# Second cross-attention of a six-part network: tensor work ordered by tile of four batches instead of by batch

### What is the reference?

```python
def _L1_xattn_ref(queries, keys, values, mask, W_Q, W_K, W_V, W_O):
    DK = DV = 64
    b, skv, _ = keys.shape
    sq = queries.shape[1]
    Q = (queries @ W_Q).reshape(b, sq, H, DK)
    K = (keys @ W_K).reshape(b, skv, H, DK)
    V = (values @ W_V).reshape(b, skv, H, DV)
    scores = jnp.einsum('bqhd,bkhd->bhqk', Q, K)
    scores = jnp.where(mask == 0, -jnp.inf, scores)
    probs = jax.nn.softmax(scores / DK ** 0.5, axis=-1)
    attn = jnp.einsum('bhqk,bkhd->bqhd', probs, V).reshape(b, sq, H * DV)
    return attn @ W_O

x = x + _L0_xattn_ref(_layernorm(x), ctx_1024, ctx_1024, ...)
x = x + _L0_attn_ref(_layernorm(x), ...)
x = x + _L0_ffn_ref(_layernorm(x), ...)
x = x + _L1_xattn_ref(_layernorm(x), ctx_1024, ctx_1024, mask, W_Q, W_K, W_V, W_O)   # here
x = x + _L1_attn_ref(_layernorm(x), ...)
x = x + _L1_ffn_ref(_layernorm(x), ...)
```

### What was edited?

TensorE now goes by tiles: the scores of four batches in a run, then the output product of the tile two back, the last key's product, the four quarters of the next tile's queries, and then the values of four batches in a run (the last batch of the tile before and the first three of this one). The eight PSUM banks are two sets of four; each batch's scores or values take a whole set, and the sets change places from tile to tile. VectorE takes the maxima of four batches, then the probabilities of the first, the output addition, and the probabilities of the other three; ScalarE likewise. The masked scores are written straight to PR, which with PT now has four buffers instead of two; SM is gone. The loads of cT and C are issued four batches at a time. Each engine's work per tile is the same. Loops, loads and GpSimd are left out of the diff, and so are empty lines.

```diff
-        C = sb("c_C", [P, NV, NKB, D])
+        C = sb("c_C", [P, BPT, NKB, D])
         cT = sb("c_cT", [D, NC_, SK])
         QP = sb("c_QP", [D, 2, BPT, H, SQ])
-        SM = sb("c_SM", [P, 2, 4, SK])
-        PR = sb("c_PR", [P, 2, 4, SK])
-        mx, nmx, den, rden = (sb(n, [P, 2, 4]) for n in ("c_mx", "c_nmx", "c_den", "c_rden"))
-        PT = sb("c_PT", [P, 2, NKB, 4, SQ])
+        PR = sb("c_PR", [P, BPT, 4, SK])
+        mx, nmx, den, rden = (sb(n, [P, BPT, 4]) for n in ("c_mx", "c_nmx", "c_den", "c_rden"))
+        PT = sb("c_PT", [P, BPT, NKB, 4, SQ])
         OT = sb("c_OT", [D, 2, H, BPT, SQ])
...
-        b_s = [psum(f"c_bs{i}") for i in range(4)]
-        b_o = psum("c_bo", (P, 4, 512))
+        bank = [psum(f"c_b{i}", (P, 4, 512)) for i in range(2)]
+        b_s = [bank[0][:, i, :] for i in range(4)]
...
+            def queries(tile, c, banks):
                 for i in range(4):
-                    last = nc.tensor.matmul(b_o[:, i, P:2 * P], A[:, 4 * c + i, :],
+                    last = nc.tensor.matmul(banks[:, c, i * P:(i + 1) * P], A[:, 4 * c + i, :],
                                             sh.XNT[:, ds(tile * P, P)], start=True, stop=True)
                 last.then_inc(q_ps, 1)
-            def scores(s):
-                g, r = s.g, s.r
-                pe.wait_ge(ct_in[r], 16 * (s.eights(0) + 1))
-                wait(pe, last_cp, g + 1)
-                if r % 4 == 0:
-                    wait(pe, q_ev, 4 * (s.tile + 1))
+            def scores(s, b, banks):
+                t, buf = s.g, BPT * s.r + b
+                pe.wait_ge(ct_in[buf], 16 * (s.twos + 1))
+                wait(pe, last_cp, BPT * t + b + 1)
+                if b == 0:
+                    wait(pe, q_ev, 4 * (t + 1))
+                if b < 2:
+                    wait(pe, o_ev, BPT * (t - 1) + b + 2)
                 for hg in range(4):
-                    wait(pe, s_mx, 4 * (g - 1) + hg + 1)
-                    if hg == 0 and r % 4 == 3:
-                        wait(pe, y_ev, s.fours(-7) + 1)
-                    if hg == 3 and r % 4 == 2:
-                        wait(pe, l_ev, s.fours(-6) + 1)
-                    nc.tensor.matmul(b_s[hg][:, 0:SK], QP[:, r // 4 % 2, r % 4, 4 * hg:4 * hg + 4, :], cT[:, r, :],
+                    if b > 1:
+                        wait(pe, s_mx, 16 * t + 4 * (b - 2) + hg + 1)
+                    nc.tensor.matmul(banks[:, hg, 0:SK], QP[:, s.r, b, 4 * hg:4 * hg + 4, :], cT[:, buf, :],
                                      start=True, stop=True).then_inc(s_ps, 1)
-            def values(s):
-                g, buf = s.g, (s.r - 2) % NV
-                pe.wait_ge(c_in[buf], 64 * (s.fours(-2) + 1))
-                wait(pe, t_ok, 4 * (g - 1))
-                wait(pe, o_ev, g - 2)
-                wait(pe, q_ev, g + 5 if s.on(-5) else B)
+            def values(s, g, b, rounds, banks):
+                pe.wait_ge(c_in[b], 64 * rounds)
+                wait(pe, t_ok, 4 * g + 4)
                 pe.sem_inc(taken_values, 1)
                 for kb in range(NKB):
                     for h in range(4):
                         rows = slice(32 * h, 32 * h + 32)
-                        last = nc.tensor.matmul(b_o[:, h, 0:P], C[rows, buf, kb, :], PT[rows, s.r % 2, kb, :, :],
+                        last = nc.tensor.matmul(banks[:, h, 0:P], C[rows, b, kb, :], PT[rows, b, kb, :, :],
                                                 start=(kb == 0), stop=(kb == NKB - 1), tile_position=(32 * h, 0))
                 last.then_inc(av_ps, 1)
             def step(s):
-                g, r = s.g, s.r
+                t, par = s.g, s.r
+                first, second = bank[par], bank[1 - par]
                 if s.on(0):
-                    scores(s)
-                if r % 4 == 2 and s.on(6):
-                    t, tp = s.fours(-6), (r - 6) // 4 % 2
-                    wait(pe, o_ev, 4 * t + 4)
-                    wait(pe, l_ev, t + 1)
-                    pe.wait_ge(vb_in[tp], 16 * (s.eights(-6) + 1))
+                    scores(s, 0, first)
+                    scores(s, 1, second)
+                    scores(s, 2, first)
+                    scores(s, 3, second)
+                if s.on(2):
+                    wait(pe, o_ev, BPT * (t - 1) if s.on(0) else min(BPT * (t - 1) + 3, B))
+                    wait(pe, l_ev, t - 1)
+                    pe.wait_ge(vb_in[par], 16 * s.twos)
                     if s.on(0):
-                        wait(pe, s_mx, 4 * g + 1)
+                        wait(pe, s_mx, 16 * t + 13)
                     for h in range(H):
-                        nc.tensor.matmul(b_s[0][:, SPARE:SPARE + D], OT[:, tp, h, :, :], BH[:, h, :],
+                        nc.tensor.matmul(second[:, 0, 0:D], OT[:, par, h, :, :], BH[:, h, :],
                                          start=(h == 0), stop=False)
-                    nc.tensor.matmul(b_s[0][:, SPARE:SPARE + D], LT[:, :, :], VB[:, tp, :], start=False, stop=True
+                    nc.tensor.matmul(second[:, 0, 0:D], LT[:, :, :], VB[:, par, :], start=False, stop=True
                                      ).then_inc(y_ps, 1)
-                if s.on(-5):
-                    queries(s.fours(5), (r + 1) % 4, g - 2)
-                if r % 4 == 1 and s.on(5):
-                    wait(pe, x_ok, 4 * s.fours(-5) + 4)
+                if s.on(1):
+                    wait(pe, x_ok, BPT * t)
                     if s.on(0):
-                        wait(pe, s_mx, 4 * g + 4)
-                    nc.tensor.matmul(b_s[3][:, SPARE:SPARE + SQ], XL[:, (r - 5) // 4 % 2, :, :, :],
+                        wait(pe, s_mx, 16 * t + 14)
+                    nc.tensor.matmul(second[:, 1, 0:SQ], XL[:, 1 - par, :, :, :],
                                      sh.fold[:, :], start=True, stop=True).then_inc(l_ps, 1)
-                if s.on(2):
-                    values(s)
+                if s.on(-1):
+                    for c in range(4):
+                        wait(pe, s_mx, 16 * t + 8 + c + 1)
+                        pe.sem_inc(taken_queries, 1)
+                        queries(t + 1, c, first)
+                if s.on(1):
+                    wait(pe, y_ev, t - 1)
+                    wait(pe, l_ev, t)
+                    if s.on(0):
+                        wait(pe, s_mx, 16 * t + 16)
+                    values(s, BPT * t - 1, 3, t, second)
+                if s.on(0):
+                    wait(pe, q_ev, 4 * (t + 2) if s.on(-1) else 4 * NT)
+                    values(s, BPT * t, 0, t + 1, first)
+                    wait(pe, o_ev, BPT * t)
+                    values(s, BPT * t + 1, 1, t + 1, second)
+                    wait(pe, o_ev, BPT * t + 1)
+                    values(s, BPT * t + 2, 2, t + 1, first)
             pe.wait_ge(vb0_ok, 1)
-            for c in range(5):
-                queries(c // 4, c % 4, 0)
-            run(pe, step, 3)
+            for c in range(4):
+                queries(0, c, bank[1])
+            run(pe, step, 2)
         @block.scalar
         def _(act):
             nc.scalar.activation(warm[:, :], sh.ident[:, 0:1], ACT.Exp)
-            def queries(tile, par, c):
+            def queries(tile, par, c, banks):
                 wait(act, q_ps, 4 * tile + c + 1)
-                wait(act, s_ps, 16 * (tile - 1))
                 nc.scalar.activation(QP[:, par, :, 4 * c:4 * c + 4, :].rearrange("p b h q -> p h b q"),
-                                     b_o[:, :, P:2 * P].rearrange("p h (b q) -> p h b q", b=BPT), ACT.Copy
+                                     banks[:, c, :].rearrange("p (h b q) -> p h b q", h=4, b=BPT), ACT.Copy
                                      ).then_inc(q_ev, 1)
+            def exps(s, b):
+                wait(act, s_nmx, BPT * s.g + b + 1)
+                for hg in range(4):
+                    nc.scalar.activation(PR[:, b, hg, :], PR[:, b, hg, :], ACT.Exp, bias=nmx[:, b, hg:hg + 1],
+                                         scale=SCALE, accum_out=den[:, b, hg:hg + 1]).then_inc(e_ok, 1)
+            def outputs(g, b, par, banks):
+                wait(act, av_ps, g + 1)
+                nc.scalar.activation(OT[:, par, :, b, :].rearrange("p (a h) q -> p h a q", h=4),
+                                     banks[:, :, 0:P].rearrange("p h (a q) -> p h a q", a=4), ACT.Copy
+                                     ).then_inc(o_ev, 1)
             def step(s):
-                g, r = s.g, s.r
-                par = r % 2
+                t, par = s.g, s.r
+                first, second = bank[par], bank[1 - par]
+                if s.on(0):
+                    for b in range(BPT):
+                        exps(s, b)
+                if s.on(-1):
+                    for c in range(4):
+                        queries(t + 1, 1 - par, c, first)
                 if s.on(1):
-                    wait(act, s_nmx, g)
-                    wait(act, t_ok, 4 * (g - 2))
-                    wait(act, x_ok, g - 2)
-                    for hg in range(4):
```

(173 more changed lines are left out.)

4 lines of the change are left out of this document (1 added, 3 removed).

### What did one profiled run look like?

The page is one execution under the profiler, slowest core; times in us unless marked ns, Lnnn a source line. Parts: engine busy times, 40 slices in busy tenths (PEclk is TensorE's granted clock), DMA queues, the critical chain, the costliest instruction groups (busy, mean ns, idle before and its releaser), DMA issues. The chain is left out here.

```text
span 2568.7 us, 80109 instructions
## 1 busy us (share of the span) xinstructions
PE 2161.9 (84%) x26048; PEld 1663.7 (65%) x26087; DVE 1665.2 (65%) x5552; ACT 1426.2 (56%) x3655; POOL 460.5 (18%) x1109
## 2 busy tenths in 40 slices
PE   5999999988749997999999999997556025499998
PEld 3788887867636665899999999996135014344444
DVE  4777777777654443787778777877999888610110
ACT  4888888876612223455555555554777557532221
POOL 2555555533223320000000000000000030000000
PEclk9999999999869998999999999999888555799999
DMA  3222222210100002444444444442000000100001
GB/s 87 83 78 77 76 76 76 78 37 1 27 0 0 0 0 75 106 123 113 111 111 123 113 112 111 120 114 84 0 0 0 0 2 3 47 1 0 0 0 33
DMA packets 257634, 140.91 MB, mean 55 GB/s; under 512 B 40176, under 2 KB 255616, under 8 KB 257152
## 3 DMA queue, kind: packets, MB, share of 16 engines
q1 hardware_dynamic: 257536, 139.61, 20.7%
HBM read 118.57 MB, written 20.97 MB: 54 GB/s over the span
## 5 line engine op out<-in xcount | busy, mean ns | idle before, releaser
L1089 DVE CUSTOM_DVE_ANT_0 c_SM<-c_bs,c_MB 128x257 f32<-128x257 f32 x512 | 206.4, 419 | 102.4 <-PE c_bs L992 101.7
L1066 ACT ACTIVATE c_OT<-c_bo 128x512 f32<-128x512 f32 x128 | 76.5, 597 | 352.0 <-PE c_bo L1005 352.0
L1005 PE MATMUL c_bo<-c_PT,c_C 32*128 32x128 f32 x8192 | 264.5, 276 | 2.4 <-DVE c_PT L1104 1.5
L992 PE MATMUL c_bs<-c_cT,c_QP 128*128 128x257 f32 x1024 | 256.4, 393 | 0.0
L684 ACT ACTIVATE a_PR<-a_SM,a_nmx 128x257 f32<-128x257 f32 x512 | 253.3, 499 | 4.0 <-POOL a_XL L459 3.6
L1060 ACT ACTIVATE c_PR<-c_SM,c_nmx 128x257 f32<-128x257 f32 x512 | 253.4, 505 | 0.0
L1005 PEld LDWEIGHTS c_bo<-c_PT,c_C 32*128 32x128 f32 x8192 | 240.3, 186 | 16.1 <-issue 3.9
L731 DVE CUSTOM_DVE_ANT_0 a_SM<-a_bs,a_MB 128x257 f32<-128x257 f32 x512 | 187.9, 423 | 61.2 <-PE a_bs L552 42.8
L992 PEld LDWEIGHTS c_bs<-c_cT,c_QP 128*128 128x128 f32 x1024 | 183.8, 190 | 36.8
L1104 DVE STREAM_TRANSPOSE c_PT<-c_PR 128x256 f32<-128x256 f32 x512 | 181.2, 411 | 0.0
L957 POOL TENSOR_TENSOR c_XL<-quarter,c_PR 128x16 f32<-128x16 f32 x128 | 27.7, 217 | 702.5 <-DVE c_PR L1099 702.5
(11 more groups left out here) (487 smaller groups left out, 4898.1 us busy)
## 6 DMA issues: line engine op xcount, KB each, us to landing
c_C<-in_ctx_dram SPq DMA_DIRECT2D x512, 128.0 KB, 2.8
a_C<-in_ctx_dram SPq DMA_DIRECT2D x128, 128.0 KB, 2.1
ctxT_dram<-a_cT SPq DMA_DIRECT2D x128, 128.0 KB, 1.8
c_cT<-ctxT_dram SPq DMA_DIRECT2D x128, 128.0 KB, 2.5
a_MK<-in_mask_Bx1xSxS_bk_dram SPq DMA_DIRECT2D x128, 32.1 KB, 1.9
X<-in_x_dram SPq DMA_DIRECT2D x4, 512.0 KB, 6.2
g_h<-in_L_ffn_h_w_dram SPq DMA_DIRECT2D x2, 1024.0 KB, 8.4
out_dram<-X SPq DMA_DIRECT2D x1, 2048.0 KB, 8.7
```

The lines of the kernel that those rows point to most:

```text
L992: nc.tensor.matmul(b_s[hg][:, 0:SK], QP[:, r // 4 % 2, r % 4, 4 * hg:4 * hg + 4, :], cT[:, r, :], start=True, stop=True).then_inc(s_ps, 1)
L1005: last = nc.tensor.matmul(b_o[:, h, 0:P], C[rows, buf, kb, :], PT[rows, s.r % 2, kb, :, :], start=(kb == 0), stop=(kb == NKB - 1), tile_po ...
L1089: nc.vector.tensor_tensor_reduce(SM[:, par, hg, :], b_s[hg][:, 0:SK], MB[:, :], 1.0, NEG1, ALU.add, ALU.max, mx[:, par, hg:hg + 1]).then_i ...
```

### How fast was the old version?

| what | us |
|---|---|
| median of 3 runs | 2575.49 |
| profiled execution, its own time | 2570.44 |
| its span in the trace | 2568.7 |
| PE busy, whole span | 2161.9 (84%) |
| DVE busy, whole span | 1665.2 (65%) |
| ACT busy, whole span | 1426.2 (56%) |
| L992 scores, PE, 1024 passes | 256.4 |
| L1005 values, PE, 8192 passes | 264.5 |
| L976 queries, PE, 1024 passes | 140.1 |
| L1021 output product, PE, 1024 passes | 119.6 |

### Faster or slower?

Change in run time: -1.3%.

The changed kernel takes 2540.28 us (median of 4 runs, 2539.85 to 2541.38) where the kernel before took 2575.32 in the same comparison: 35.0 us less, a ratio of 0.987 with a 95% interval of 0.9858 to 0.9882. The profiled execution has a span of 2538.9 us.

A forecast was written before the change was run, and what follows sets the result against it. The prediction took TensorE to bound the changed stage. From 2575.5 us it took 44 us for fewer round trips between full array and strips and added 2 us for slower first tiles: about 2533 us, range 2520 to 2560.

The forecast's parts named there:

- TensorE bounds the stage and no pass is taken away: Changed stage: TensorE busy 670 of 670 us at granted clock 1.00; a tile keeps its 356 passes and takes 23.3 us.
- The time lies at the switches, 0.46 us a round trip: TensorE between full array and 32-row strips: 0.46 us lost a batch, three fewer trips save 1.4 us a tile, 44 us.
- the steady step of strip passes: The 64 value passes of a batch: 0.027 us a step after taking 0.10 off for the long first record, all 1.73 us.
- Every wait of TensorE is met at least 0.5 us early: New order laid out with old durations: no wait holds TensorE; the tightest is the evacuation of values two batches back.
- VectorE's total, 79% busy: VectorE in the changed stage: 79% of 23.3 is 18.4 us a tile, under the 21.9 us a tile would then take.
- The first tiles cost 2 us: Start of the stage: the first tiles fill the pipeline more slowly, adding some 2 us.
- VectorE's chain in series with TensorE: Rival, coarser order: waits of 2 us a tile outweigh the gain, about 2595 us; slower by over 0.2% had chance 0.10.

### Why was the prediction right in direction and a little high in size?

The forecast was 2533 us within 2520 to 2560, by a saving of 42 us; the kernel takes 2540.28, 35.0 less than 2575.32. It is faster because TensorE, which was busy all of the time in the second cross-attention, now goes from the full array to 32-row strips and back once per tile of four batches instead of four times. Four steps carried the forecast.

**TensorE bounds the stage and no pass is taken away: right.** It was busy 670 of 670 us; after, 645.87 of 650, at the same granted clock of 1.00, and a steady tile fell from 23.28 to 22.45 us with the same 356 passes.

**The time lies at the switches, 0.46 us a round trip: the mechanism was right, the size too large.** The forecast took the steps inside a run of one kind from the rows of before, added them up to 4.35 us a batch where 4.81 pass, and put the rest down to one trip from the full array to the strips and back. A two-pass full-array product put between batches of values cost 0.55 us each time in either kernel (2643.43 against 2573.45 us in the old order with 128 of them, tiles of 24.10 against 22.45 us with three of them in the new). Put among queries, where the array is full anyway, it cost 0.20 to 0.22, and on one strip between the same values 0.22. What the switch adds is therefore 0.33 to 0.35 us, and three fewer a tile are worth 1.0 to 1.05, not 1.4. The term was mis-sized through the steady step of strip passes. It was read as 0.027 us from a run of 64 after taking 0.10 off for a long first record. Runs of other lengths show that nothing had to be taken off: 32 passes (the old order with its values split in two) span 1.17 us, 64 span 2.07, 192 span 5.64 and 256 span 7.43, so further passes take (2.07 - 1.17) / 32 = 0.0281, (5.64 - 2.07) / 128 = 0.0279 and (7.43 - 5.64) / 64 = 0.0280. With 0.028 the 64 passes are 1.79 us and not 1.73, the forecast's own sum gives 4.41 instead of 4.35, and a trip is worth 0.40 us and not 0.46. That is 1.2 us a tile, and 1.18 is what lies between the old tiles and those without the wait told next (23.28 - 22.10). The inserted products put the trip a little lower, at 0.35; they price it as a difference of two breaks, and the 0.05 between the two ways is open. The Trainium skill, page TensorEngine Tiling (Array Packing), section Tiling Modes, says that changing the tiling mode drains the engine, while another tile of the same mode does not. The trace agrees in kind, 0.55 us with a change of mode against 0.22 without; the page has no price.

**Every wait of TensorE is met at least 0.5 us early: wrong.** The output product follows the scores and needs the thirteenth of sixteen maxima. VectorE starts its first one 0.90 us after the scores start and needs 1.83 to 2.18 us a batch where scores need 1.76, so it came late in every steady tile: the output product started 0.38 us later than the scores would have let it in one kind of tile and 0.11 in the other (14 idle times of 0.22 us on the matmul side, 13.6 us in 28 on the weight loads), and tiles alternate between 22.60 and 22.30 us. With half of the queries put between scores and output product the wait is gone, tiles take 22.08 to 22.12 us and the kernel 2531.59. So this step hid 0.35 us a tile, 8.7 us in all by the clock; without it the kernel ends within 2 us of the forecast. That nearness is partly luck: a trip counted 0.06 us too dear, 6 us over 96 trips, is made up by edges that gave 6 us where 2 were to be lost. VectorE's total, 79% busy, gave no warning: a total under the bound does not say that each product of the chain comes in time for one consumer in the middle of the tile.

**The first tiles cost 2 us: wrong in sign.** The edges gave about 6 us, mainly at the start: the first scores start 6.45 us after the first queries and not 12.9. Each quarter of the queries has its own bank now, where each had waited 0.69 us for the copy of the one before: 2.0 us. One quarter fewer goes ahead: 1.86 us, moved and not saved. And the granted clock went from 0.50 (1.2 GHz) to 1.00 (2.4 GHz) at about 1024.0 us, with TensorE at work without a gap, where before it did so at about 1034.7: 2.6 us. No run separates the clock from the waits. The forecast had neither the waits nor the clock.

Together: 26 us in the steady tiles and 6 at the edges, 32.0 in the stage by the trace, 35.0 by the clock. The last 3 are not placed: the profiled execution of the old kernel was 5 us below its own median, the stages behind this one took 782.6 us in it against 785.2 in the new one's profile, and in three later comparisons the old kernel's median was 2573.45, 2573.37 and 2574.14 us, so that 1 to 2 us of the 35.0 are scatter between comparisons. The gain of queries and scores in runs was not separated from that of values in a run; since every run of one kind ends in the same switches, the experiments price the switch and not the kinds. The new sets of banks, the four buffers and the loads issued by four came with the new order and were not tested alone; three trips put back into the new kernel cost 1.06 us of the 1.18 that a tile gains without the wait, which leaves them about 0.1 us in a steady tile. The rival, VectorE's chain in series with TensorE for 2 us a tile, did not come about, only the 0.35 us of it that the output product met.

### What carries over to other kernels?

When TensorE is busy all the time and works partly on the full array and partly on row strips, count the changes between the two and multiply by what a short run shows against a long one; here each round trip was worth 0.35 to 0.40 us at a granted clock of 1.00, and gathering four batches took 35 us out of 2575. Take the steady step from the longest run at hand, or from two lengths, and not from one short run less a guess for its start. When a stage starts at the lower clock, gaps in its first work are worth a look: here the granted clock rose 10 us sooner after the first queries when they ran without gaps, though no run tested that alone. When work is gathered into coarse runs, look up for each run which result of another engine it needs first and put work without that need in between: moving two quarters of the queries ahead of the output product gave another 8.7 us, and taking such a filler away (values between queries and the reuse of their bank) cost 43 together with one more round trip.

### What did the runs show of the hardware?

- A round trip between the full 128-row array and 32-row strips costs TensorE 0.33 to 0.35 us beyond what any break costs, by tiles; by clock 37.0 us over 96, 0.39, of which 1.3 us are a stretch at the lower granted clock. It does not depend on waits standing there: the products that force it carry none.
- A two-pass product of 32 columns is not nearly free: 0.20 to 0.22 us each, whether full among full ones or on one strip among strips.
- Strip passes of 128 columns go at 0.028 us each, four strips together, at a granted clock of 1.00; runs of 32, 64, 192 and 256 passes span 1.17, 2.07, 5.64 and 7.43 us.
- At the start of the stage the granted clock was 0.50, and eight passes of queries took 2.07 us where they take 1.05 at 1.00. It rose to 1.00 at about 1024.0 us where TensorE had run without a gap since 1020.14, and at about 1034.7 where it had stopped for 0.69 us after each 2.07 since 1020.57.
- The waits and semaphore steps between the quarters of the queries cost TensorE nothing that could be measured: with one wait left of four and no step, tiles stayed at 22.30 and 22.60 us.
